# A field attention tower on one core: two PSUM slots used in turn against one region for each kind of product

## The chip, the cores and the metric

One core of a Trainium2 chip runs the whole program. The metric is the device time of one execution in microseconds (us), lower is better. Engines: PE (TensorE), DVE (VectorE), ACT (ScalarE), POOL (GpSimd) and SP (SyncE, which here only issues transfers). Matmuls write to PSUM, which has eight banks of 512 f32 columns.

## The reference

```python
e = stack([tbl_f[ids[:, f]] for f in range(33)], axis=1)      # 512 x 33 x 128
row, col = np.triu_indices(33, k=1)                           # 528 pairs of fields
inner = e[:, row] * e[:, col]                                 # 512 x 528 x 128
fm = relu(einsum('bpd,ad->bpa', inner, attn_W) + attn_b)
scores = einsum('ba,bpa->bp', gnn, fm)
attn = softmax(scores, axis=1)
z = concat([gnn, einsum('bp,bpd->bd', attn, inner) * 100.0])
h = relu(concat([z, gnn]) @ W_top1 + b_top1)                  # 384 -> 512
h = relu(h @ W_top2 + b_top2)                                 # 512 -> 256
y = h @ W_top3                                                # 256 -> 1
```

## The kernel before, in words

The batch of 512 is worked in 4 tiles of 128 rows. POOL gathers the rows of 33 tables (33 indirect transfers a tile) into `rows` and stores them to `rows_dram`; PE transposes them, and ACT copies them into `emb`, with feature on the partitions and, for each batch row, 33 fields and the first 16 again, so that a pair of fields is a product of `emb` with itself shifted by 1 to 16. A quad is four batch rows (one in each group of 32 of the tile): 4 x 528 = 2112 product columns. There are 128 quads in all, 32 a tile; t is the tile, k a body of two quads, n the quad.

For each quad, DVE multiplies (`products`, L346): six shifts into `prod_d` (792 columns), ten into `prod_s` (1320 columns). The direct product `wT x prod_d` runs in f32 (`multiply`, step 0, L662). The split product is made from two parts in f32r: ACT copies `prod_s` to `high` (two halves, L535), DVE subtracts to give `low` (L353), and PE sums w_hi x high, w_hi x low and w_lo x high in PSUM (steps 1 and 2, L669, 330 columns each). An f32 matmul of the source is two matmul instructions in the trace, an f32r one is one. The three results of a quad go in turn to two slots of `ps`, two banks each; ACT empties a slot with a relu into `fm` (L527), after which the slot may be filled again:

```python
slot = (3 * q + j) % 2
wait(pe, s_relu, m - 1)
```

The scores of a quad (`score`, L696) are four matmuls with 32 columns of weights, side by side on the four column groups, for each half of the 528 pairs; their weights are `pick`, loaded by a transfer for each quad from `diag`. They are summed over the tile's quads in `ps_sc`.

PE's order in a quad: direct, (y share), first split step, scores of the quad before, (transposes), second split step. The side work stands in bodies 5 to 13 of a tile: transposes of the next tile from `stage`, a copy of `rows` loaded by SP (L683), and the shares of y for the tile before, 9 batch rows each (L712; stacks of three rows, 99 partitions; DVE multiplies and sums them, L368 and L376). Softmax of the tile before stands in bodies 1 to 3. The five bodies 7 to 11 are a hardware loop on every engine, all other bodies are written out. After the last tile comes a tail: the tower over the first 384 rows, the last softmax, y of the last tile (L783) and the tower over the last 128 rows (L742, L752, L760).

Of the kernel before, what the change touches and what calls it, by code (L numbers as in the profile page):

```python
# [17 lines left out]
BODIES = QUADS // 2  # L18
DIRECT = 6
SPLIT = SHIFTS - DIRECT  # L20
DCOLS = DIRECT * FIELDS
SCOLS = SPLIT * FIELDS
HALF = PAIRS // 2
BANK = 512
STACK = 3
YTRIPLES = 3
YROWS = STACK * YTRIPLES
YCOLS = STACK * FIELDS
YSHARES = -(-TILE // YROWS)
YREST = TILE - (YSHARES - 1) * YROWS  # L30
GROUPS = (YSHARES + 1) // 2

YLOADS = ((GROUPS - 1) * (1 + STACK) + 1 + YREST, (GROUPS - 1) * (1 + STACK))
# [3 lines left out]
SQUARE = FIELDS * FIELDS  # L37
FIRST_SIDE = 5
LAST_SIDE = FIRST_SIDE + GROUPS
REPEATS = 4  # L40
XFIELDS = 4
PRO = 10
SIDE = 2 * GROUPS + 2
# [4 lines left out]
def field_attention_tower(nc, gnn, ids, tables, w1, b1, w2, b2, w3, attn_w, attn_b, out):  # L48
# [6 lines left out]

# [4 lines left out]
    with ExitStack() as ctx:  # L60
# [8 lines left out]
        stage = sb("stage", [128, XFIELDS * DIM])  # L69
        emb = [sb(f"emb{i}", [128, TILE * WIDE]) for i in range(3)]  # L70
        prod_d = sb("prod_d", [128, 2, QUAD * DCOLS])
        prod_s = sb("prod_s", [128, 2, QUAD * SCOLS])
        high = sb("high", [128, 2, QUAD * SCOLS], f32r)
        low = sb("low", [128, 2, QUAD * SCOLS], f32r)
        fm = sb("fm", [128, 2, QUAD * PAIRS])
        gnn_sb = sb("gnn_sb", [128, TILES, DIM])
        gT = sb("gT", [128, BATCH])
        diag = [sb(f"diag{i}", [128, QUADS * QUAD * 32]) for i in range(2)]
        pick = sb("pick", [128, 2, QUAD * 32])
# [13 lines left out]
        yrows = sb("yrows", [YCOLS, 2 * YTRIPLES, DIM])  # L93
        ymat = sb("ymat", [YCOLS, 2 * YTRIPLES, YCOLS])
# [5 lines left out]

        tail_rows = emb[1][0:YCOLS, 0:TSTACKS * DIM].rearrange("p (m d) -> p m d", d=DIM)
        tail_mat = emb[2][0:YCOLS, 0:TSTACKS * YCOLS].rearrange("p (m i) -> p m i", i=YCOLS)
        tail_tmp = prod_s[:, :, 0:TGROUP * YCOLS]
        w1_sb = diag[0][:, 0:3 * HID1].rearrange("p (c n) -> p c n", c=3)
        w2_sb = diag[0][:, 3 * HID1:3 * HID1 + 4 * HID2].rearrange("p (c n) -> p c n", c=4)
        h1 = fm[:, :, :].rearrange("p a n -> p (a n)")[:, 0:4 * BATCH]
        h2 = fm[:, :, :].rearrange("p a n -> p (a n)")[:, 4 * BATCH:6 * BATCH]
        y_sb = ytmp[0:1, :, :].rearrange("p h n -> p (h n)")[:, 0:BATCH]

        ps = ctx.enter_context(nc.psum_tensor("ps", [128, 4, BANK], f32))  # L110
        ps_sc = ctx.enter_context(nc.psum_tensor("ps_sc", [128, 2, BANK], f32))
        ps_y = ctx.enter_context(nc.psum_tensor("ps_y", [128, 2, BANK], f32))

# [5 lines left out]
        s_field = [sem(f"s_field{i}") for i in range(9)]  # L119
        s_rows_out = sem("s_rows_out")  # L120
        s_stage = sem("s_stage")
        s_emb = sem("s_emb")
        s_diag = sem("s_diag")
        s_pick = [sem("s_pick0"), sem("s_pick1")]
        s_split_w = sem("s_split_w")
        s_prod_d = sem("s_prod_d")
        s_prod_s = sem("s_prod_s")
        s_high = sem("s_high")
        s_low = sem("s_low")
        s_main = sem("s_main")  # L130
        s_relu = sem("s_relu")
# [10 lines left out]
        s_square_last = sem("s_square_last")  # L142
# [15 lines left out]
        def segments():  # L158

            for t in range(TILES):  # L160
                for k in range(FIRST_SIDE + 2):
                    yield t, k, 1
                yield t, FIRST_SIDE + 2, GROUPS - 3
                for k in range(LAST_SIDE - 1, BODIES):
                    yield t, k, 1

        def run(eng, body):
            for t, k, n in segments():
                if n == 1:
                    body(t, k, k)  # L170
                else:
                    with eng.Fori(0, n) as i:
                        body(t, k + i, k)

        def wait(eng, s, v):

            if not isinstance(v, int) or v > 0:
                eng.wait_ge(s, v)
# [5 lines left out]
        def side_x(t, k0):  # L184
            return t < TILES - 1 and FIRST_SIDE <= k0 <= LAST_SIDE

        def side_y(t, k0):
            return t > 0 and FIRST_SIDE <= k0 < LAST_SIDE

        def store_square(eng, t, stored):  # L190

            dst = square_dram[t]
            eng.dma_start(dst[:, 0:SHIFTS * FIELDS], folded[:, :]).then_inc(stored, 16)
            eng.dma_start(dst[:, SHIFTS * FIELDS:SQUARE], square[:, SHIFTS * FIELDS:SQUARE]).then_inc(stored, 16)
# [4 lines left out]
        def _(sp):  # L199
# [9 lines left out]
            def pick_load(t, k, q):  # L209

                sp.wait_ge(s_diag, t + 1)
                wait(sp, s_scores, 2 * (BODIES * t + k) + q - 1)
                sp.dma_start(pick[:, q, :], diag[t % 2][:, bass.ds((2 * k + q) * 128, 128)]).then_inc(s_pick[q], 16)

            def side_loads(t, g, h):

                first_group = isinstance(g, int) and g == 0
                last_group = isinstance(g, int) and g == GROUPS - 1

                wait(sp, s_y, YSHARES * t if first_group else YSHARES * t + 2 * g + h - 1)  # L220
                stacked, n = (YREST, 1) if last_group else (STACK, YTRIPLES)
                row = t * TILE + 2 * YROWS * g + YROWS * h
                src = AP(tensor=rows_dram, offset=row * (FIELDS * DIM),
                         ap=[[DIM, stacked * FIELDS], [STACK * FIELDS * DIM, n], [1, DIM]])
                sp.dma_start(yrows[0:stacked * FIELDS, YTRIPLES * h:YTRIPLES * h + n, :], src)\
                    .then_inc(s_yload[h], 16)
                for r in range(stacked):
                    lane = slice(FIELDS * r, FIELDS * (r + 1))
                    src = AP(tensor=square_dram, offset=(row + r) * SQUARE,
                             ap=[[FIELDS, FIELDS], [STACK * SQUARE, n], [1, FIELDS]])  # L230
                    sp.dma_start(ymat[lane, YTRIPLES * h:YTRIPLES * h + n, lane], src).then_inc(s_yload[h], 16)  # L231

            def body(t, k, k0):
                pick_load(t, k, 0)
                if FIRST_SIDE - 1 <= k0 < LAST_SIDE - 1 and t > 0:
                    if k0 == FIRST_SIDE - 1:
                        sp.wait_ge(s_square, t)
                        store_square(sp, t - 1, s_square_out)
                        sp.wait_ge(s_rows_out, 16 * t)
                        sp.wait_ge(s_square_out, 32 * t)  # L240
                    side_loads(t - 1, k - FIRST_SIDE + 1, 0)
                pick_load(t, k, 1)
                if FIRST_SIDE - 1 <= k0 < LAST_SIDE - 2 and t > 0:
                    side_loads(t - 1, k - FIRST_SIDE + 1, 1)
                if FIRST_SIDE - 1 <= k0 < LAST_SIDE and t < TILES - 1:

                    j = k - FIRST_SIDE + 1
                    sp.wait_ge(s_field[j], 16 * group_size(j) * (t + 2))
                    sp.wait_ge(s_xpose, PRO + SIDE * t + 2 * (k - FIRST_SIDE + 1))
                    if k0 == LAST_SIDE - 1:  # L250
                        sp.dma_start(stage[:, 0:DIM], rows[:, FIELDS - 1, :]).then_inc(s_stage, 16)
                    else:
                        sp.dma_start(stage[:, :], rows[:, bass.ds(XFIELDS * (k - FIRST_SIDE + 1), XFIELDS), :]
                                     .rearrange("p f d -> p (f d)")).then_inc(s_stage, 16)

            def last_tile_loads(k):

                if k < STACK:

                    sp.wait_ge(s_rows_out, 16 * TILES)  # L260
                    sp.wait_ge(s_z, YSHARES * (TILES - 2))
                    n = -(-(TILE - k) // STACK)
                    src = AP(tensor=rows_dram, offset=((TILES - 1) * TILE + k) * FIELDS * DIM,
                             ap=[[DIM, FIELDS], [STACK * FIELDS * DIM, n], [1, DIM]])
                    sp.dma_start(tail_rows[FIELDS * k:FIELDS * (k + 1), 0:n, :], src).then_inc(s_tail_rows, 16)
                elif k == STACK:
                    for q in range(2):
                        sp.wait_ge(s_pick[q], 16 * BODIES * (TILES - 1))
                    sp.dma_start(w1_sb, w1.rearrange("(c p) n -> p c n", p=128)).then_inc(s_mlpload, 16)
                else:  # L270
                    sp.dma_start(w2_sb, w2.rearrange("(c p) n -> p c n", p=128)).then_inc(s_mlpload, 16)

            for t in range(TILES):
                for k in range(FIRST_SIDE):
                    body(t, k, k)
                    if t == TILES - 1:
                        last_tile_loads(k)
# [52 lines left out]
        def _(dve):  # L330
# [68 lines left out]
            def body(t, k, k0):  # L399
# [11 lines left out]
                if t > 0 and k0 == 2:  # L411
                    softmax_max(t - 1)
# [404 lines left out]
```

## Time and profile before

| | us |
|---|---|
| median of 3 runs (704.51 to 706.4) | 704.53 |
| profiled execution as a whole | 712.76 |
| its span, first to last instruction | 711.0 |
| PE, DVE, ACT, POOL busy | 655.6, 555.6, 527.5, 204.0 |

Busy times come from the one profiled execution; its span is the base of sums. The end of a matmul in the trace includes the time its last columns take through the array, so starts are read rather than ends. In a timeline row the columns are start, length, engine, line, operation, tiles, shape, count; in brackets stands how long the engine sat idle before it and what released it. PEld is the load of weights, which runs beside the matmuls where it can.

### The profile page before, as it was taken

To read this page: it belongs to the slowest core of one execution; us is meant where nothing else is said; L and a number is where in the kernel's file an instruction comes from. 1 tells how busy PE (TensorE), PEld (TensorE's weight loads), DVE (VectorE), ACT (ScalarE), POOL (GpSimd) and SP (SyncE) were. 2 spreads that over 40 slices of the span, in tenths; PEclk is the share of its full clock that TensorE was granted. 3 is DMA by queue.
4 is the path that set the end of the run, shared out by engine and by line. 5 is a ranking of instruction groups with operands and counts; after the bars stand their busy time and mean duration, and the time that the engine had idled before them with its cause. 6 is when DMAs were issued, how large, how long until landed. Compare 5 with 4: busy or idle time off the path is not lost.

```text
span 711.0 us, 13248 instructions
## 1 busy us (share of the span) xinstructions
PE 655.6 (92%) x4649; PEld 457.4 (64%) x4649; DVE 555.6 (78%) x512; ACT 527.5 (74%) x753; POOL 204.0 (29%) x143
## 2 busy tenths in 40 slices
PE   1239999999999989999999899999999999999987
PEld 0127666566666667776666677776666677776576
DVE  5049887787899878888899878887899899998223
ACT  2338888788988868788988778879988777778501
POOL 6748886000888500002888300000000000010000
PEclk9999999999999999999999999999999999999975
DMA  3241123311111433211111622210035322200120
GB/s 68 54 151 42 46 78 103 120 41 35 49 49 49 169 118 84 77 51 41 46 51 49 216 71 78 83 57 17 16 83 114 114 54 52 51 13 18 37 32 1
DMA packets 67468, 47.63 MB, mean 67 GB/s; under 512 B 25502, under 2 KB 60318, under 8 KB 66911
## 3 DMA queue, kind: packets, MB, share of 16 engines
q1 hardware_dynamic: 62623, 29.72, 15.4%
q0 software_dynamic: 4800, 17.31, 7.9%
q8 instruction: 28, 0.46, 0.3%
q14 instruction: 17, 0.14, 0.1%
HBM read 21.24 MB, written 10.88 MB: 45 GB/s over the span
## 4 chain that ended last, share of the span: by engine, by line
PE 81%; issue 5%; DMA 4%; POOL 4%; ACT 3%; SPq 1%; DVE 1%; ACTq 0%; DVEq 0%
PE ps L669 34%; PE ps L662 19%; PE ps_sc L696 17%; POOL rows L304 4%; PE ps_y L712 4%; DMA stage<-rows 3%; PE ps L683 3%; ACT emb L477 2%; PE ps L742 1%; PE ps_y L783 1%; PE ps_sc L783 1%; PE ps L752 1%; SPq L231 1%; ACT fm L527 1%; DMA square_scratch<-square 0%
## 5 line engine op out<-in xcount | busy, mean ns | idle before, releaser
L527 ACT ACTIVATE fm<-ps,attn_b_sb 128x660 f32<-128x660 f32 (+1 forms) x384 | 321.6, 848 | 110.7 <-PE ps L669 110.0
L353 DVE TENSOR_TENSOR low<-prod_s,high 128x1320 fp32r<-128x1320 f32 x128 | 196.4, 1534 | 81.2 <-ACT high L535 66.9
L304 POOL DMA_INDIRECT rows<-in_tbl_dram,ids_sb x132 | 197.3, 1495 | 190.2 <-DMA stage<-rows 143.0
L346 DVE TENSOR_TENSOR prod_s<-emb 128x1320 f32<-128x1320 f32 (+3 forms) x130 | 195.7, 1506 | 0.0
L662 PE MATMUL ps<-prod_d,wT 128*128 128x396 f32 x512 | 192.6, 499 | 1.3 <-DVE prod_d L346 1.3
L535 ACT ACTIVATE high<-prod_s 128x660 fp32r<-128x660 f32 x256 | 191.8, 750 | 1.8 <-DVE prod_s L346 1.8
L669 PE MATMUL ps<-high,w_hi 128*128 128x330 f32 x512 | 148.6, 371 | 4.4 <-ACT emb L477 1.8
L346 DVE TENSOR_TENSOR prod_d<-emb 128x792 f32<-128x792 f32 (+3 forms) x130 | 125.4, 964 | 33.7 <-ACT emb L477 33.7
L696 PE MATMUL ps_sc<-fm,pick 128*32 128x264 f32 x2048 | 140.5, 392 | 1.0 <-ACT fm L527 1.0
L669 PEld LDWEIGHTS ps<-high,w_hi 128*128 128x128 f32 x512 | 81.8, 191 | 68.8 <-ACT fm L527 32.0
L669 PE MATMUL ps<-low,w_hi 128*128 128x330 f32 x512 | 120.2, 316 | 0.0
L669 PE MATMUL ps<-high,w_lo 128*128 128x330 f32 x512 | 120.1, 316 | 0.0
L662 PEld LDWEIGHTS ps<-prod_d,wT 128*128 128x128 f32 x512 | 92.9, 191 | 38.5 <-issue 2.2
L669 PEld LDWEIGHTS ps<-low,w_hi 128*128 128x128 f32 x512 | 88.2, 190 | 0.0
L669 PEld LDWEIGHTS ps<-high,w_lo 128*128 128x128 f32 x512 | 88.0, 190 | 0.0
L696 PEld LDWEIGHTS ps_sc<-fm,pick 128*32 128x32 f32 x2048 | 53.5, 109 | 50.9 <-issue 23.0
L327 POOL MEMSET emb<- 99x4257 f32 x1 | 3.7, 3656 | 235.0 <-DVE zT L376 235.0
L477 ACT ACTIVATE emb<-ps 128x256 f32 (+3 forms) x60 | 39.6, 662 | 24.0 <-PE ps L638 24.0
L712 PEld LDWEIGHTS ps_y<-ymat,yrows 99*128 99x128 f32 (+1 forms) x258 | 35.9, 192 | 12.8
L638 PE MATMUL ps<-ident,rows 128*128 128x128 f32 x33 | 9.4, 436 | 31.8 <-DMA rows<-in_tbl_dram,ids_sb 31.8
L712 PE MATMUL ps_y<-ymat,yrows 99*128 99x99 f32 (+1 forms) x258 | 35.0, 270 | 0.0
L638 PEld LDWEIGHTS ps<-ident,rows 128*128 128x128 f32 x33 | 5.9, 216 | 35.4 <-DMA rows<-in_tbl_dram,ids_sb 35.4
(64 smaller groups left out, 205.5 us busy)
## 6 DMA issues: line engine op xcount, KB each, us to landing
rows_scratch<-rows POOLq DMA_DIRECT2D x4, 2112.0 KB, 6.9
pick<-diag SPq DMA_DIRECT2D x128, 64.0 KB
yrows<-rows_scratch SPq DMA_DIRECT2D x42, 148.5 KB
stage<-rows SPq DMA_DIRECT2D x24, 256.0 KB, 2.3
rows<-in_tbl_dram,ids_sb POOLq DMA_INDIRECT x132, 2.9
ymat<-square_scratch SPq DMA_DIRECT2D x126, 12.8 KB
emb<-rows_scratch SPq DMA_DIRECT2D x2, 709.5 KB
square_scratch<-square SPq DMA_DIRECT2D x4, 280.5 KB, 2.5
```

Of the source, the lines that this page charges most:

```text
L304: return pool.indirect_dma_start(out=rows[:, f, :], out_offset=None, in_=tables[f], in_offset=bass.IndirectOffsetOnAxis(ap=ids_sb[:, t, f: ...
L346: return nc.vector.tensor_tensor(o, a, b, ALU.mult)
L353: nc.vector.tensor_tensor(low[:, q, :], prod_s[:, q, :], high[:, q, :], ALU.subtract).then_inc(s_low, 1)
L477: return nc.scalar.activation(dst, src, ACT.Copy)
L527: nc.scalar.activation(dst, src, ACT.Relu, bias=attn_b_sb[:, 0:1]).then_inc(s_relu, 1)
L535: nc.scalar.activation(high[:, q, part], prod_s[:, q, part], ACT.Copy).then_inc(s_high, 1)
L638: last = nc.tensor.transpose(ps[:, 2 * (v % 2), c * TILE:(c + 1) * TILE], rows[:, f + c, :], ident[:, :])
L662: last = nc.tensor.matmul(ps[:, 2 * slot + c, 0:2 * DCOLS], wT[:, :], prod_d[:, q, c * 2 * DCOLS:(c + 1) * 2 * DCOLS], start=True, stop=True)
L669: last = nc.tensor.matmul(ps[:, 2 * slot + c, 0:SCOLS], w[:, :], p[:, q, g * SCOLS:(g + 1) * SCOLS], start=(a == 0), stop=(a == 2))
L683: last = nc.tensor.transpose(ps[:, 2 * slot + c, SCOLS:SCOLS + TILE], stage[:, (2 * q + c) * DIM:(2 * q + c + 1) * DIM], ident[:, :])
L696: last = nc.tensor.matmul(ps_sc[32 * g:32 * g + 32, c, 0:HALF], pick[:, q, 32 * g:32 * g + 32], fm[:, q, g * PAIRS + c * HALF:g * PAIRS + ...
L712: last = nc.tensor.matmul(ps_y[:, h, m * YCOLS:m * YCOLS + lanes], yrows[0:lanes, YTRIPLES * h + m, :], ymat[0:lanes, YTRIPLES * h + m, 0: ...
```

## The change

Everything is now written out, without hardware loops, and the work of a quad n is cut in another way:
- The 528 pairs are split into 174 direct and 354 split ones. DVE makes all 2112 columns with one operation into `prod`, two quads ahead of PE.
- PSUM is given out by kind: banks 0 and 1 for the direct product (2 x 348 columns), banks 2 to 4 for the split product (3 x 472), bank 5 for transposes and y, banks 6 and 7 for scores.
- The split product goes pass by pass: w_hi x high, w_lo x high, w_hi x low, each over the three banks. The copy to `high`, `low` and the relu are one instruction each; the direct product has a relu of its own.
- PE's order: direct(n+1), for even n the scores of quads n-2 and n-1, (transposes in even k from 6 to 22, or a y share in nine odd k), split(n).
- Scores read their weights straight from `diag`, which is kept in two halves; the pick loads go. The f32 operands of the direct product and of the scores are now cut in runs of 87 and 118 columns.
- Transposes read `rows` directly, four at a time; the stage copies go, and a tile's gathers wait group by group for the transposes that read the group before.
- A y share has 15 batch rows, with 9 shares a tile instead of 15.

```diff
-DIRECT = 6
-SPLIT = SHIFTS - DIRECT
+XBANKS, XB = 2, 87
+YBANKS, YB = 3, 118
+XPAIRS = XBANKS * XB
+YPAIRS = YBANKS * YB
+AUX = XBANKS + YBANKS
+X_SLOTS = tuple(6 + 2 * j for j in range(XEVENTS))
+Y_SLOTS = (7, 11, 13, 15, 19, 21, 25, 27, 29)
 # DVE
+            def product(n):
...
+                wait(dve, s_xmm, n - 1)
+                wait(dve, s_low, n - 1)
+                products(n, 0, FIELDS).then_inc(s_prod, 1)
+            def low_part(n):
+                dve.wait_ge(s_high, n + 1)
+                wait(dve, s_ymm, n - 1)
...
+            for n in range(ALL):
+                if n + AHEAD < ALL:
+                    product(n + AHEAD)
...
+                if n + 1 < ALL:
+                    low_part(n + 1)
 # ACT
+            def high_part(n):
+                act.wait_ge(s_prod, n + 1)
+                wait(act, s_low, n - 1)
+                wait(act, s_ymm, n - 1)
...
+            def relu_x(n):
+                act.wait_ge(s_xmm, n + 1)
+                wait(act, s_scores, batches_done(n - 4))
...
+            def relu_y(n):
+                act.wait_ge(s_ymm, n + 1)
+                wait(act, s_scores, batches_done(n - 3))
+                nc.scalar.activation(fm_y[:, n % 3, :].rearrange("p (c m) -> p c m", c=YBANKS),
+                                     pp[:, XBANKS:AUX, 0:QUAD * YB], ACT.Relu, bias=attn_b_sb[:, 0:1])\
+                    .then_inc(s_reluy, 1)
+            for n in range(ALL):
+                if n + 1 < ALL:
+                    high_part(n + 1)
+                    relu_x(n + 1)
...
+                relu_y(n)
 # PE
+            def direct(n):
+                pe.wait_ge(s_prod, n + 1)
+                wait(pe, s_relux, n)
+                for c in range(XBANKS):
+                    rhs = AP(tensor=prod, offset=(n % 2) * QUAD * PAIRS + c * XB,
+                             ap=[[2 * QUAD * PAIRS, 128], [PAIRS, QUAD], [1, XB]])
...
+                last.then_inc(s_xmm, 1)
+            def split(n):
+                s, cols = n % 2, QUAD * YB
+                pe.wait_ge(s_high, n + 1)
+                wait(pe, s_reluy, n)
+                for a, (w, p) in enumerate(((w_hi, high), (w_lo, high), (w_hi, low))):
+                    if a == 2:
+                        pe.wait_ge(s_low, n + 1)
+                    for c in range(YBANKS):
+                        last = nc.tensor.matmul(pp[:, XBANKS + c, 0:cols], w[:, :], p[:, s, c * cols:(c + 1) * cols],
+                                                start=(a == 0), stop=(a == 2))
+                last.then_inc(s_ymm, 1)
+            def score(m):
+                pe.wait_ge(s_relux, 2 * m + 2)
+                pe.wait_ge(s_reluy, 2 * m + 2)
...
+            direct(0)
+            for n in range(ALL):
+                if n + 1 < ALL:
+                    direct(n + 1)
+                if n % 2 == 0 and n > 0:
+                    score(n // 2 - 1)
+                if t < TILES - 1 and k in X_SLOTS:
...
+                    transposes(j, AUX)
+                if t > 0 and k in Y_SLOTS:
...
+                    y_multiply(t - 1, Y_SLOTS.index(k))
+                split(n)
+            score(ALL // 2 - 1)
```

## Rows read from the trace of the kernel before

**Rows 1.** The page's busy time: us, share of the span, instructions.
```profile
PE 655.6 (92%) x4649; PEld 457.4 (64%) x4649; DVE 555.6 (78%) x512; ACT 527.5 (74%) x753; POOL 204.0 (29%) x143
```
**Rows 2.** The page's chain that ended last, shares by engine.
```profile
PE 81%; issue 5%; DMA 4%; POOL 4%; ACT 3%; SPq 1%; DVE 1%; ACTq 0%; DVEq 0%
```
**Rows 3.** Timeline, one quad without side work: start, us, engine, line.
```profile
82.24 1.49 PE L662 MATMUL ps<-prod_d,wT 128*128 128x396 f32 x4
82.44 0.81 ACT L527 ACTIVATE fm<-ps,attn_b_sb 128x660 f32<-128x660 f32 x1 [0.68 <-PE ps L669]
83.15 0.75 ACT L535 ACTIVATE high<-prod_s 128x660 fp32r<-128x660 f32 x1
...
84.58 0.60 PEld L696 LDWEIGHTS ps_sc<-fm,pick 128*32 128x32 f32 x16 [0.20 <-issue]
...
85.61 0.57 PE L669 MATMUL ps<-high,w_hi 128*128 128x330 f32 x2
...
86.02 0.46 PE L669 MATMUL ps<-low,w_hi 128*128 128x330 f32 x2
...
86.32 0.47 PE L669 MATMUL ps<-high,w_lo 128*128 128x330 f32 x2
...
86.62 1.49 PE L662 MATMUL ps<-prod_d,wT 128*128 128x396 f32 x4
...
86.82 0.81 ACT L527 ACTIVATE fm<-ps,attn_b_sb 128x660 f32<-128x660 f32 x1 [0.68 <-PE ps L669]
```
**Rows 4.** Timeline, one quad with y share and transposes.
```profile
290.29 1.49 PE L662 MATMUL ps<-prod_d,wT 128*128 128x396 f32 x4
...
291.61 0.81 PE L712 MATMUL ps_y<-ymat,yrows 99*128 99x99 f32 x6
...
294.33 0.20 PEld L683 LDWEIGHTS ps<-ident,stage 128*128 128x128 f32 x2 [0.42 <-issue]
...
295.53 0.83 PE L662 MATMUL ps<-prod_d,wT 128*128 128x396 f32 x2
```
**Rows 5.** Groups by line and shape: busy us, mean ns of one | idle before.
```profile
L527 ACT ACTIVATE fm<-ps,attn_b_sb 128x660 f32<-128x660 f32 x256 | 208.0, 812 | 110.2 <-PE ps L669 110.0
...
L535 ACT ACTIVATE high<-prod_s 128x660 fp32r<-128x660 f32 x256 | 191.8, 750 | 1.8 <-DVE prod_s L346 1.8
...
L346 DVE TENSOR_TENSOR prod_s<-emb 128x1320 f32<-128x1320 f32 x86 | 131.3, 1527 | 0.0
...
L527 ACT ACTIVATE fm<-ps,attn_b_sb 128x792 f32<-128x792 f32 x128 | 117.6, 919 | 0.5 <-PE ps L662 0.5
...
L346 DVE TENSOR_TENSOR prod_d<-emb 128x792 f32<-128x792 f32 x86 | 84.0, 977 | 0.0
```
**Rows 6.** Timeline, PE waiting for a copy of ACT; gathered rows stored.
```profile
120.66 0.62 ACT L477 ACTIVATE emb<-ps 128x256 f32 x1
...
121.33 0.30 PEld L669 LDWEIGHTS ps<-high,w_hi 128*128 128x128 f32 x2 [0.72 <-ACT emb L477]
121.33 0.57 PE L669 MATMUL ps<-high,w_hi 128*128 128x330 f32 x2
...
121.74 0.47 PE L669 MATMUL ps<-low,w_hi 128*128 128x330 f32 x2
121.79 0.58 POOL L325 DMA_DIRECT2D rows_scratch<-rows  x1 [2.33 <-DMA rows<-in_tbl_dram,ids_sb]
```
**Rows 7.** Who waited for whom: us in total, times, longest.
```profile
PE ps L683 <- DMA stage<-rows: 5.4, 3, 2.3
```
**Rows 8.** Timeline of the opening.
```profile
46.17 1.31 ACT L477 ACTIVATE emb<-ps 128x512 f32<-128x512 f32 x2 [4.18 <-PE ps L638]
...
54.69 0.75 PE L669 MATMUL ps<-low,w_hi 128*128 128x330 f32 x2
...
55.24 0.75 PE L669 MATMUL ps<-high,w_lo 128*128 128x330 f32 x2
...
55.79 1.64 PE L662 MATMUL ps<-prod_d,wT 128*128 128x396 f32 x4
```
**Rows 9.** Timeline, the last scores.
```profile
667.08 1.10 PE L696 MATMUL ps_sc<-fm,pick 128*32 128x264 f32 x16 [0.99 <-ACT fm L527]
...
668.23 0.61 ACT L540 ACTIVATE scores<-ps_sc 128x528 f32<-128x528 f32 x1 [1.30 <-PE ps_sc L696]
```

More of the change, by code:

```diff
@@ L68, in field_attention_tower @@
         rows = sb("rows", [128, FIELDS, DIM])
-        stage = sb("stage", [128, XFIELDS * DIM])
         emb = [sb(f"emb{i}", [128, TILE * WIDE]) for i in range(3)]
[L71 to L75, printed above, removed]
+        prod = sb("prod", [128, 2, QUAD * PAIRS])
+        high = sb("high", [128, 2, YCOLS], f32r)
+        low = sb("low", [128, 2, YCOLS], f32r)
+        fm_x = sb("fm_x", [128, 4, XCOLS])
+        fm_y = sb("fm_y", [128, 3, YCOLS])
         gnn_sb = sb("gnn_sb", [128, TILES, DIM])
         gT = sb("gT", [128, BATCH])
-        diag = [sb(f"diag{i}", [128, QUADS * QUAD * 32]) for i in range(2)]
-        pick = sb("pick", [128, 2, QUAD * 32])
+        diag = [sb(f"diag{h}", [128, QUADS // 2 * 128]) for h in range(2)]
         wn = sb("wn", [128, DIM])
@@ L156, in field_attention_tower @@
         s_out = sem("s_out")
[L158 to L173, printed above, removed]
         def wait(eng, s, v):
-            if not isinstance(v, int) or v > 0:
+            if v > 0:
                 eng.wait_ge(s, v)
@@ L182, in group_size, with x_count, y_count, batches_done @@
             return min(XFIELDS, FIELDS - XFIELDS * j)
[L184 to L194, printed above, removed]
+        def x_count(t, k):
+            return PRO + XEVENTS * min(t, TILES - 1) + (sum(s < k for s in X_SLOTS) if t < TILES - 1 else 0)
+        def y_count(t, k):
+            return YEVENTS * (t - 1) + sum(s < k for s in Y_SLOTS) if t > 0 else 0
+        def batches_done(n):
+            return n // 2 + 1 if n >= 0 else 0
         block = ctx.enter_context(nc.Block())
@@ L207, in _, with store_square @@
                 sp.dma_start(b2_sb[:, :], b2.rearrange("(c p) -> p c", p=128)).then_inc(s_mlpload, 16)
[L209 to L222, printed above, removed]
-                src = AP(tensor=rows_dram, offset=row * (FIELDS * DIM),
[L224 to L227, printed above, removed]
+            def store_square(t):
+                sp.wait_ge(s_square, t + 1)
+                dst = square_dram[t]
+                sp.dma_start(dst[:, 0:SHIFTS * FIELDS], folded[:, :]).then_inc(s_square_out, 16)
+                sp.dma_start(dst[:, SHIFTS * FIELDS:SQUARE], square[:, SHIFTS * FIELDS:SQUARE]).then_inc(s_square_out, 16)
+                sp.wait_ge(s_square_out, 32 * (t + 1))
@@ new lines, in y_loads @@
+            def y_loads(t, j):
+                h = j % 2
+                wait(sp, s_y, YEVENTS * t + j - 1 if j >= 2 else YEVENTS * t)
+                row = t * TILE + YROWS * j
+                full = YTRIPLES if j < YEVENTS - 1 else YREST // STACK
+                rest = 0 if j < YEVENTS - 1 else YREST % STACK
+                src = AP(tensor=rows_dram, offset=row * (FIELDS * DIM),
+                         ap=[[DIM, STACKED], [STACKED * DIM, full], [1, DIM]])
+                sp.dma_start(yrows[:, YTRIPLES * h:YTRIPLES * h + full, :], src).then_inc(s_yload[h], 16)
+                if rest:
+                    src = AP(tensor=rows_dram, offset=(row + STACK * full) * (FIELDS * DIM),
+                             ap=[[DIM, rest * FIELDS], [1, DIM]])
+                    sp.dma_start(yrows[0:rest * FIELDS, YTRIPLES * h + full, :], src).then_inc(s_yload[h], 16)
+                for r in range(STACK):
@@ L228, in side_loads @@
                     lane = slice(FIELDS * r, FIELDS * (r + 1))
+                    n = full + (r < rest)
                     src = AP(tensor=square_dram, offset=(row + r) * SQUARE,
@@ L283, in _ @@
[L283 to L284 removed]
+            store_square(t)
             sp.wait_ge(s_tail_zero, 1)
@@ new lines, in _ @@
+            dve.wait_ge(s_copied, PRO - 2)
+            for n in range(AHEAD):
+                products(n, 0, early)
+            dve.wait_ge(s_copied, PRO)
+            dve.wait_ge(s_emb, REPEATS)
+            for n in range(AHEAD):
+                products(n, early, FIELDS - early).then_inc(s_prod, 1)
+            low_part(0)
+            for n in range(ALL):
+                t, k = n // QUADS, n % QUADS
+                if n + AHEAD < ALL:
+                    product(n + AHEAD)
+                if t > 0 and k == 1:
@@ L691, in score @@
-            def score(n, q, first, last_quad):
-                pe.wait_ge(s_relu, 3 * n + 3)
-                for c in range(2):
-                    for g in range(QUAD):
-                        last = nc.tensor.matmul(ps_sc[32 * g:32 * g + 32, c, 0:HALF],
-                                                pick[:, q, 32 * g:32 * g + 32],
-                                                fm[:, q, g * PAIRS + c * HALF:g * PAIRS + (c + 1) * HALF],
-                                                start=first, stop=last_quad)
+            nc.tensor.transpose(pp[:, 0, 0:128], wn[:, :], ident[:, :])
@@ new lines, in _, with transposes @@
+            for t in range(TILES):
+                last = nc.tensor.transpose(pp[:, 1, t * 128:(t + 1) * 128], gnn_sb[:, t, :], ident[:, :])
+            last.then_inc(s_xpose, 1)
+            def transposes(j, bank):
+                for c in range(group_size(j)):
+                    last = nc.tensor.transpose(pp[:, bank, c * TILE:(c + 1) * TILE], rows[:, XFIELDS * j + c, :],
+                                               ident[:, :])
+                last.then_inc(s_xpose, 1)
+            for j in range(XEVENTS):
+                pe.wait_ge(s_field[j], 16 * group_size(j))
+                if j >= 2:
+                    pe.wait_ge(s_copied, j)
+                transposes(j, XBANKS + j % 2)
@@ new lines, in score @@
+            def score(m):
+                t, k = 2 * m // QUADS, 2 * m % QUADS
+                if t > 0 and k == 0:
+                    pe.wait_ge(s_sc_out, t)
+                pe.wait_ge(s_diag, 2 * t + 2 * k // QUADS + 1)
+                pe.wait_ge(s_relux, 2 * m + 2)
+                pe.wait_ge(s_reluy, 2 * m + 2)
+                for n in (2 * m, 2 * m + 1):
+                    kk, first, end = n % (QUADS // 2), n % QUADS == 0, n % QUADS == QUADS - 1
+                    for bank, fm, pairs, banks, b in ((SCX, fm_x, XPAIRS, XBANKS, XB), (SCY, fm_y, YPAIRS, YBANKS, YB)):
+                        slots = 4 if bank == SCX else 3
+                        for g in range(QUAD):
+                            rhs = AP(tensor=fm, offset=(n % slots) * QUAD * pairs + g * b,
+                                     ap=[[slots * QUAD * pairs, 128], [QUAD * b, banks], [1, b]])
+                            last = nc.tensor.matmul(
+                                pp[32 * g:32 * g + 32, bank, 0:pairs].rearrange("p (c i) -> p c i", c=banks),
+                                diag[n % QUADS * 2 // QUADS][:, kk * 128 + 32 * g:kk * 128 + 32 * g + 32], rhs,
+                                start=first, stop=end)
```

529 lines of the change are left out of this document (190 added, 339 removed).

## The prediction

> **What bounds the kernel now.** I read four views. The busy shares [rows 1] show PE at 92%, DVE 78%, ACT 74%. The chain that ended last [rows 2] is 81% PE. So the price of the change has to be read from PE's own timetable, and the view for that is the timeline of one quad without side work [rows 3]. It repeats every 4.38 us (82.24 to 86.62). In it the four direct instructions (a matmul in f32 is two instructions) take 1.33, the split ones come in pairs 0.30 to 0.31 apart, so 0.152 each for 330 columns, twelve of them 1.83, and from the first weights of the scores (84.58) to the first split matmul that starts late (85.61 plus 0.10, see below) are 1.12. 1.33 + 1.83 + 1.12 + about 0.1 at the start of the scores is 4.38. PE waits for almost nothing, because the split product goes through two halves of PSUM in turn: while ACT empties one, PE fills the other. A quad with y and transposes takes 5.23 [rows 4], 0.85 more.
>
> **Durations for the new instructions.** All are scaled from rows with the same engine and operands.
> - ACT relu: 660 columns 0.812, 792 columns 0.919 [rows 5], so 0.81 to 0.83 ns a column and about 0.26 fixed. The new relu_x (696) is 0.84, relu_y (1416) 1.44. The copy to high takes 0.750 for 660, so 1.38 for 1416. Behind each other on ACT they start 0.1 before the last ended (82.44 + 0.81 against 83.15 [rows 3]).
> - DVE: 1320 columns 1.527, 792 columns 0.977 [rows 5]: 1.04 ns a column and 0.15. The one product (2112) is 2.35, low (1416) 1.63.
> - PE direct: 396 columns come every 0.333, so 348 every 0.293 and four 1.17 (before 1.33). PE scores: 528 columns in all as before, 0.88 of streaming a quad, and 0.24 around them [rows 3], which is now paid once in two quads. PE split: nine matmuls of 472 columns. 330 columns take 0.1375 at full clock and came every 0.152. If the surplus of 0.0145 is a fixed one, 472 columns take 0.211 and nine 1.90; if it grows with the columns, 0.217 and 1.955; if it has to do with weight loads that a longer matmul hides, 0.20 and 1.80. The trace of before has no second width in this type at full clock, so I take the middle, S = 1.90, and keep both ends.
>
> A rule on this: the Trainium skill ("TensorE: Matmul & The Clock Gate", Back-to-back issue gap) has warm matmuls start N/2.4 + 2.5 ns apart. The direct rows agree (0.333 for 792 cycles), the split rows do not (0.152 against 0.140). By the rule S would be 1.79, and the estimate of this text about 12 us lower.
>
> **Sums by engine.** A pair of quads costs PE 2 x (1.17 + 1.90) + 1.76 + 0.24 = 8.1 against 8.76 before; ACT 2 x (0.74 + 1.34 + 1.28) = 6.7 against 7.1; DVE 2 x 3.96 = 7.9 against 7.5 (the product now waits for low's end, so nothing overlaps). By PE's sum alone the change saves 0.6 a pair.
>
> **The wait that the change adds.** The split product of a quad now fills three banks in three passes, and one relu_y empties all three. split(n) waits for relu_y(n-1), and the scores of a batch wait for it too. Between split(n-1) and split(n) PE has only direct(n+1), 1.17. Two delays are needed. From the end of a stream to the start of the relu: the last pair of split matmuls starts at 86.32, the next stream at 86.62, the relu at 86.82 [rows 3], so 0.20. From the end of an ACT instruction to PE: the copy of emb ended at 121.28, the waiting weights started at 121.33, and the first two matmuls took 0.41 instead of 0.31 because their weights were not loaded ahead [rows 6], so 0.06 + 0.10.
> - Quad with odd n: S ends, 0.20, relu_y 1.44, 0.16, S again: 1.80 + S = 3.70. The direct product lies inside the 1.80 and PE stands still for 0.63.
> - Quad with even n: S ends, 0.20 + 1.44 + 0.06, then the scores of two quads 1.76 + 0.24, then S: 3.70 + S = 5.60. The direct product here needs relu_x of the quad before it, which ACT ends 0.20 + 1.34 + 1.28 + 0.84 = 3.66 after the split before last; with 0.16 it starts 0.12 late and is still done before relu_y.
> - The pair: 9.30, a quad 4.65 against 4.38.
> DVE's part stays under it: low(n+1) starts when high(n+1) is there, 2.97 into the pair; product, low and product follow, the last done at 10.95, two before direct(n+4) asks for it at 13.1. What is queued behind the waiting PE instructions (split, then the next direct product) is what ACT waits for next, so the delays close a ring and add up in full. With a y share DVE has 7.92 + 0.67 + 0.66 less overlap = 9.1 in a pair that then lasts 9.8.
>
> **Side work.** Four transposes at 0.065 (two weight loads in 0.20, of which one takes about 0.14 [rows 4]) and a change of shape, 0.35, are on PE's path in 27 even quads: 9.5. Their emb copy is hidden, since relu_y comes 0.9 later. A y share is ten instructions at 0.108 (six in 0.81 with one of 0.27 [rows 4]), 1.08; in an odd quad 0.63 of it fills the standstill, so about 0.50 x 27 = 13.5. The repeats of emb (0.71 each, twelve) delay relu_y only where no y stands beside them, softmax's exponential (0.73) stands ahead of a relu_y three times: together 5. The pick loads and the stage copies go; PE waited 5.4 for stage in all [rows 7], and the y loads start when square is stored, some 14 us into a tile, and are needed at about 34, so SP's queue hides them: a share issues four transfers (the last of a tile five), nine shares in place of fifteen, and no pick load stands between them. In the last tile the tower's weights and the tail's rows stand on SP between shares 1 and 2; what they wait for (the last transposes, the y of the tile before) is long past. The gathers of tile 1 end near 122 as before (their rows are stored at 121.79 [rows 6]), the last transposes need them at 163. If this cover were gone, each late group would cost PE its wait, as the stage copy did.
>
> **Start and end.** Before, quad 0 was split by 55.79 [rows 8]. After, the last emb copy ends at 47.48 as before, the rest of the first product (4 x 16 x 21 elements, 1.55) at 49.1, direct(0) at the low clock (four of 696 cycles, 0.58 each) at 51.5, relu_x(0) at 52.5, direct(1) at 54.9, and nine split matmuls that begin at the low clock (330 columns every 0.275 [rows 8], which is 1.2 GHz; 472 every 0.393) end at about 57.5. The tail from the last score to the end is 711.0 - 668.1 = 42.9 (the last scores stream until about 668.05 and are copied from 668.23 [rows 9]; 668.1 is taken); the copy is now two instructions, 0.25 more.
>
> **The sum.** 57.5 + 3.7 (quad 1) + 63 x 9.30 = 585.9, + 9.5 + 13.5 + 5 = 675.1; last relu_y and scores 3.5: 678.6; tail 43.2: 721.8 against a span of 711.0 in this execution (712.8 as a whole). The median of the runs shown is 704.53, so by the ratio 1.0152 I expect 715.
>
> **Rivals.**
> - Evacuation is hidden after all and PE's sum decides. Pair 8.15; the y shares cost their full 1.1. 721.8 - 63.5 x 1.15 + 16 = 665, median 659. For it relu_y would have to be through in 1.17 - 0.36 = 0.81; the rows give 1.44, and no row has ACT faster. Chance 0.08. This is the case on the other side in full.
> - The longer matmuls hide the surplus: S = 1.80, pair 9.10, span 709.1, median 702.7: no change to a trace of a gain. The point from which the chain costs nothing is a pair of 9.13, S = 1.815. Chance 0.15.
> - The operands cut in runs of 87 and 118 columns stream more slowly than the contiguous ones of before. 10% on the scores is 0.18 a pair, 11 us, median 726; more would be worse. Nothing in the trace shows a streaming operand with gaps. Chance 0.12.
> - DVE becomes the bound: its product at 2.35 and low at 1.63 are a mere extrapolation from 1320, and 8% more makes the y pairs 9.8. It would then cost 5 to 15 us more, 720 to 730. Chance 0.05.
> - My forecast, the chain through relu_y with S between 1.83 and 1.955: own range 705 to 724. Chance 0.60.
>
> Of the rules, the Trainium skill ("Perfetto Trace Analysis", Optimizing Scalar/DVE Operations) says that grouping into larger operations can improve throughput if the engine is saturated, and that breaking them up may help where Scalar or Vector cause bubbles elsewhere. Here ACT is not saturated (74% [rows 1]); the rows side with the second half.
>
> **Chances and range.** 0.3% of 704.5, 2.1 us, is what a measurement of this kernel can tell. Faster: 0.08, half of the 0.15, and 0.04 for a chain whose delays I took too long: 0.20. Same: 0.10. Slower: 0.70. The range leaves out the first rival and the worst of the third: 701 to 730.
>
> **What the profile of after would show.** Split matmuls of 472 every 0.21. relu_y 1.44 long, starting 0.20 after each split stream. PE idle about 0.45 after each direct product in odd quads, released by the relu; odd quads 3.7 and even 5.6 long. ACT near 72%, PE under 90%. It is wrong if the direct product and relu_y turn out to overlap with split(n), if no idle time of PE is released by relu_y, or if the pair is under 9.1.

## The result and the profile after

The changed kernel takes 727.1 us (median of 4 runs, 726.83 to 733.19), the kernel before 705.38 beside it. The ratio is 1.0324, with a 95% interval of 1.0274 to 1.0373: slower by 3.2%. I had forecast slower, 715 with a range of 701 to 730. Sign and range held, the size did not: forecast +1.5%, measured a little over twice that. The profiled executions took 733.19 and 712.76 as a whole, spans 731.4 and 711.0, so 20.4 apart where the prediction's sum has 10.8. The tail of every kernel here runs at one of two clock levels, which are worth 6 to 9 us (last section): both medians are of the high level, both profiled executions of the low one, so an experiment's runs are set against the changed kernel's 727 at the high level and 733 at the low one.

The first view is the page's busy time; it answers to [rows 1].
```profile
PE 639.7 (87%) x4265; PEld 448.2 (61%) x4265; DVE 558.2 (76%) x346; ACT 503.6 (69%) x478; POOL 201.0 (27%) x143
```
PE and ACT have less work, DVE 2.6 us more, and the span is 20.4 longer: no engine's own work explains the loss. The chain that ended last, against [rows 2]:
```profile
PE 61%; ACT 20%; issue 8%; DVE 6%; POOL 4%; DMA 1%; DVEq 0%; ACTq 0%
PE pp L597 30%; PE pp L616 15%; ACT fm_y L486 15%; PE pp L584 5%; PE pp L630 4%; POOL rows L271 4%; DVE low L319 3%; ACT high L473 3%; DVE prod L300 3%; PE pp L565 2%; PE pp L702 2%; PE pp L661 1%; PE pp L671 1%; ACT fm_x L479 1%; DMA rows<-in_tbl_dram,ids_sb 0%
```
PE fell from 81% to 61% and ACT rose from 3% to 20%, of which 15 are one line, L486, which is relu_y. The direct product (L584), 19% before by the same view, is at 5%: it now runs beside relu_y, which is longer.

Groups by line and shape (busy us, mean ns of one), against [rows 5]:
```profile
L300 DVE TENSOR_TENSOR prod<-emb 128x2112 f32<-128x2112 f32 x126 | 296.9, 2357 | 10.3
L319 DVE TENSOR_TENSOR low<-prod,high 128x1416 fp32r<-128x1416 f32 x128 | 208.5, 1629 | 83.7 <-ACT high L473 83.3
...
L486 ACT ACTIVATE fm_y<-pp,attn_b_sb 128x1416 f32<-128x1416 f32 x128 | 184.4, 1441 | 132.7 <-PE pp L597 132.0
...
L473 ACT ACTIVATE high<-prod 128x1416 fp32r<-128x1416 f32 x128 | 176.7, 1381 | 1.7 <-DVE prod L300 1.7
L479 ACT ACTIVATE fm_x<-pp,attn_b_sb 128x696 f32<-128x696 f32 x128 | 106.7, 834 | 2.9 <-PE pp L584 2.9
```
All five durations are those forecast (2.35, 1.63, 1.44, 1.38, 0.84).

The timetable of two quads without side work, odd and then even, answers to [rows 3] (start, us, engine, line):
```profile
195.19 1.34 PE L584 MATMUL pp<-prod,wT 128*128 128x348 f32 x4
195.39 1.44 ACT L486 ACTIVATE fm_y<-pp,attn_b_sb 128x1416 f32<-128x1416 f32 x1 [2.31 <-PE pp L597]
196.73 1.38 ACT L473 ACTIVATE high<-prod 128x1416 fp32r<-128x1416 f32 x1
196.95 0.52 PEld L597 LDWEIGHTS pp<-high,w_hi 128*128 128x128 f32 x3 [0.98 <-issue]
196.98 0.88 PE L597 MATMUL pp<-high,w_hi 128*128 128x472 f32 x3 [0.44 <-ACT fm_y L486]
...
197.70 0.81 PE L597 MATMUL pp<-high,w_lo 128*128 128x472 f32 x3
...
198.34 0.81 PE L597 MATMUL pp<-low,w_hi 128*128 128x472 f32 x3
...
198.99 1.42 PE L584 MATMUL pp<-prod,wT 128*128 128x348 f32 x4
199.19 1.44 ACT L486 ACTIVATE fm_y<-pp,attn_b_sb 128x1416 f32<-128x1416 f32 x1 [0.35 <-PE pp L597]
```
```profile
200.78 0.50 PE L616 MATMUL pp<-fm_x,diag 128*32 128x174 f32 x8 [0.37 <-ACT fm_y L486]
201.07 0.80 PE L616 MATMUL pp<-fm_y,diag 128*32 128x354 f32 x8
201.66 0.51 PE L616 MATMUL pp<-fm_x,diag 128*32 128x174 f32 x8
201.96 0.81 PE L616 MATMUL pp<-fm_y,diag 128*32 128x354 f32 x8
202.69 0.92 PE L597 MATMUL pp<-high,w_hi 128*128 128x472 f32 x3
203.45 0.82 PE L597 MATMUL pp<-high,w_lo 128*128 128x472 f32 x3
204.11 0.81 PE L597 MATMUL pp<-low,w_hi 128*128 128x472 f32 x3
204.75 0.46 PE L584 MATMUL pp<-prod,wT 128*128 128x348 f32 x1
```
Read it as a ring: a split stream ends at 195.19 (where the direct product starts), relu_y starts 0.20 later, ends at 196.83, and only then come the weights of the next split product, though the direct product streamed out near 196.36. The odd quad lasts 3.80 (195.19 to 198.99), the even one 5.76 (198.99 to 204.75), and so on through the whole kernel: the starts of relu_y over its 128 quads are 3.79 and 5.76 apart wherever no side work stands. The pair is 9.55, against 8.76 before.

Waits (us in total, times, longest). In the kernel before, the matmuls of scores and split products waited 1.0 and 0.7 for a relu in all; in the changed one:
```profile
PE pp L616 <- ACT fm_y L486: 28.1, 64, 1.6
...
PE pp L597 <- ACT fm_y L486: 17.6, 37, 1.6
```
64 batches of scores and the split products of odd quads without a y share waited for relu_y, some 0.45 each beside what the drain of the direct product covers.

### The profile page after: what moved, and what is told of

It is laid out like the page before. It is cut to its first block, busy times and chain, and to the rows that moved or that the text cites. A ratio compares the mean times of both kernels' runs of the same rounds, so it can differ in the third digit from the quotient of the medians.

```text
span 731.4 us, 10747 instructions
## 1 busy us (share of the span) xinstructions
PE 639.7 (87%) x4265; PEld 448.2 (61%) x4265; DVE 558.2 (76%) x346; ACT 503.6 (69%) x478; POOL 201.0 (27%) x143
## 4 chain that ended last, share of the span: by engine, by line
PE 61%; ACT 20%; issue 8%; DVE 6%; POOL 4%; DMA 1%; DVEq 0%; ACTq 0%
PE pp L597 30%; PE pp L616 15%; ACT fm_y L486 15%; PE pp L584 5%; PE pp L630 4%; POOL rows L271 4%; DVE low L319 3%; ACT high L473 3%; DVE prod L300 3%; PE pp L565 2%; PE pp L702 2%; PE pp L661 1%; PE pp L671 1%; ACT fm_x L479 1%; DMA rows<-in_tbl_dram,ids_sb 0%
## 5 line engine op out<-in xcount | busy, mean ns | idle before, releaser
L300 DVE TENSOR_TENSOR prod<-emb 128x2112 f32<-128x2112 f32 (+2 forms) x130 | 301.8, 2323 | 48.3 <-ACT emb L431 37.9
L486 ACT ACTIVATE fm_y<-pp,attn_b_sb 128x1416 f32<-128x1416 f32 x128 | 184.4, 1441 | 132.7 <-PE pp L597 132.0
L319 DVE TENSOR_TENSOR low<-prod,high 128x1416 fp32r<-128x1416 f32 x128 | 208.5, 1629 | 83.7 <-ACT high L473 83.3
L584 PE MATMUL pp<-prod,wT 128*128 128x348 f32 x512 | 177.3, 469 | 3.5 <-DVE prod L300 2.4
L473 ACT ACTIVATE high<-prod 128x1416 fp32r<-128x1416 f32 x128 | 176.7, 1381 | 1.7 <-DVE prod L300 1.7
L597 PE MATMUL pp<-high,w_hi 128*128 128x472 f32 x384 | 115.0, 407 | 17.6 <-ACT fm_y L486 17.6
L584 PEld LDWEIGHTS pp<-prod,wT 128*128 128x128 f32 x512 | 94.6, 191 | 44.9 <-issue 14.2
L479 ACT ACTIVATE fm_x<-pp,attn_b_sb 128x696 f32<-128x696 f32 x128 | 106.7, 834 | 2.9 <-PE pp L584 2.9
L597 PE MATMUL pp<-high,w_lo 128*128 128x472 f32 x384 | 103.9, 378 | 0.0
L597 PE MATMUL pp<-low,w_hi 128*128 128x472 f32 x384 | 103.6, 378 | 0.0
L616 PE MATMUL pp<-fm_y,diag 128*32 128x354 f32 x1024 | 103.0, 459 | 0.0
L616 PE MATMUL pp<-fm_x,diag 128*32 128x174 f32 x1024 | 64.5, 315 | 28.1 <-ACT fm_y L486 28.1
L597 PEld LDWEIGHTS pp<-low,w_hi 128*128 128x128 f32 x384 | 72.2, 188 | 10.8
```

Of the source, the lines that this page charges most:

```text
L300: return nc.vector.tensor_tensor(o, a, b, ALU.mult)
L319: nc.vector.tensor_tensor(low[:, s, :].rearrange("p (c g i) -> p c g i", c=YBANKS, g=QUAD), src, high[:, s, :].rearrange("p (c g i) -> p c ...
L473: nc.scalar.activation(high[:, s, :].rearrange("p (c g i) -> p c g i", c=YBANKS, g=QUAD), src, ACT.Copy).then_inc(s_high, 1)
L479: nc.scalar.activation(fm_x[:, n % 4, :].rearrange("p (c m) -> p c m", c=XBANKS), pp[:, 0:XBANKS, 0:QUAD * XB], ACT.Relu, bias=attn_b_sb[: ...
L486: nc.scalar.activation(fm_y[:, n % 3, :].rearrange("p (c m) -> p c m", c=YBANKS), pp[:, XBANKS:AUX, 0:QUAD * YB], ACT.Relu, bias=attn_b_sb ...
L584: last = nc.tensor.matmul(pp[:, c, 0:QUAD * XB].rearrange("p (g i) -> p g i", g=QUAD), wT[:, :], rhs, start=True, stop=True)
```

## The experiments

The theory: relu_y over all three banks stands between two split products, and between a split product and the scores, so a pair is two split products, two relus with their delays, and the scores. Rivals: PE's own work got longer; the number or order of instructions is what costs; DVE sets the pace. To compare periods I read the starts of DVE's product or of relu_y through each trace; all quad times below are of stretches without side work. Ratios are against the kernel of before on the same chip.

**Bank by bank, three relus.** The part "pass by pass with one relu" undone.
```diff
+                for c in range(YBANKS):
+                    wait(pe, s_reluy, YBANKS * (n - 1) + c + 1)
+                    for a, (w, p) in enumerate(((w_hi, high), (w_lo, high), (w_hi, low))):
...
+                    last.then_inc(s_ymm, 1)
```


> The split product goes bank by bank (all three passes of a bank, then the next) and each bank has a relu of its own, which frees it alone; all else as in the changed kernel. Theory (a quad is split, then relu_y over all three banks, then split again: 1.92 + 0.20 + 1.44 + 0.22 = 3.79 in odd quads and 5.76 in even ones): two of the three relus now run beside the split product, odd quads fall to about 3.1 and even ones to about 5.5 (the scores still wait for the last relu, and ACT has 3.7 a quad), pair about 8.75 instead of 9.55, time 675 to 690. Rival one (the loss lies in PE's own work: longer f32r matmuls, operands in runs): the pair stays at 9.5, 720 or more. Rival two (ACT's three instructions cost as much as they free): 700 to 710.

Measured 688.95, ratio 0.967 (0.960 to 0.974): faster than the kernel of before and than the changed one. Pair 8.60. In the timeline of PE, the odd quad and the one place where a relu is still waited for:
```profile
172.13 0.50 PE L618 MATMUL pp<-fm_x,diag 128*32 128x174 f32 x8 [0.18 <-ACT fm_y L488]
...
176.09 1.34 PE L586 MATMUL pp<-prod,wT 128*128 128x348 f32 x4
177.00 0.64 PE L599 MATMUL pp<-high,w_hi 128*128 128x472 f32 x1
```
The split product follows the direct one with no idle time; only the scores wait, 0.18 here and 14.8 in all over 37 waits, most of it beside side work. PE's instructions are the same in kind and number as in the changed kernel, so the first rival falls, and three relus on ACT (busy 79%) cost less than they free, so the second falls in this form.

**A shorter relu_y.** `relu_y` writes `fm_y[:, n % 3, 0:2 * QUAD * YB]` from two of the three banks and leaves out the third; `fm_y` is zeroed once at the start.


> Leaves out work: relu_y covers two of the three banks, so 944 columns instead of 1416, and a third of the split features stays zero. PE's work is the same. Theory: relu_y is 0.39 shorter, and since it stands wholly on the path, every quad without y is 0.39 shorter: pair 8.77 instead of 9.55, some 50 us, of which the y shares take back about 9 because less standstill covers them: 682 to 690. Rival (PE's sum or DVE sets the pair): no change, 725.

Measured 694.95, ratio 0.975 (0.968 to 0.982), 5 us above the expected band. The band was reckoned from the median of 727, and all four runs have the low level of the tail; at that level the spans are 692.5 and 731.4, 39 us less (50 less 9 had been expected). ACT's rows:
```profile
176.07 1.05 ACT L488 ACTIVATE fm_y<-pp,attn_b_sb 128x944 f32<-128x944 f32 x1 [2.31 <-PE pp L599]
177.02 1.38 ACT L475 ACTIVATE high<-prod 128x1416 fp32r<-128x1416 f32 x1
...
179.47 1.05 ACT L488 ACTIVATE fm_y<-pp,attn_b_sb 128x944 f32<-128x944 f32 x1 [0.34 <-PE pp L599]
...
184.83 1.05 ACT L488 ACTIVATE fm_y<-pp,attn_b_sb 128x944 f32<-128x944 f32 x1 [2.31 <-PE pp L599]
```
3.40 and 5.36: relu_y is 0.394 shorter and both quads are 0.39 and 0.40 shorter. The whole of relu_y is on the path. ACT, DVE and PE are otherwise the same, so nothing else set the pair.

**Scores one quad later.**
```diff
-                if n % 2 == 0 and n > 0:
+                if n % 2 == 1 and n > 1:
                     score(n // 2 - 1)
```


> The scores of quads n-3 and n-2 stand in the odd quad n instead of those of n-2 and n-1 in the even one, so they wait for no relu that is not long done, and the first softmax steps stand one quad later. Theory: in odd quads direct and scores cover relu_y, 1.17 + 2.05 + 1.95 = 5.15; even quads become like the odd ones of before, 3.79; pair 8.95 instead of 9.55, 38 us; y shares now stand where nothing is left to cover them and cost 1.1 instead of 0.45 (15 more), transposes stand in the standstill (8 less): 693 to 700. Rival (relu_y is not what the scores wait for): no change, 725.

Measured 712.68 (703.94 to 713.52 in ten runs), ratio 1.000 (0.995 to 1.006). The runs lie in two clusters, both above the expected 693 to 700; at the high level of the tail they are 703.9 to 705.0 against the changed kernel's 727, 23 us less. So the rival falls, but the gain is smaller than expected. The pair is 9.12, not 8.95: the even quad is 3.81 as expected, the odd one 5.32 instead of 5.15.
```profile
174.90 1.39 PE L584 MATMUL pp<-prod,wT 128*128 128x348 f32 x4
...
176.22 0.50 PE L616 MATMUL pp<-fm_x,diag 128*32 128x174 f32 x8
...
178.13 0.92 PE L597 MATMUL pp<-high,w_hi 128*128 128x472 f32 x3
```
From the direct product to the scores are 1.32, not 1.17: where nothing is waited for, the change from full weights to those of 32 columns costs 0.15 by itself. In the changed kernel it lay in the standstill. The y shares cost 1.10 to 1.12 each, as expected.

**Both.** The two edits together.


> Relu and split bank by bank and scores later, both. Theory: nothing of relu_y is left on PE's path, PE's own sum decides, pair 2 x (1.17 + 1.92) + 1.78 + 0.3 = 8.3; with full y shares and transposes 660 to 670, below the kernel of before (705). Rival (DVE, 7.94 a pair and 9.07 with a y share, or ACT, 7.4, become the ring): pair 8.7 or more, 680 to 690.

Measured 669.35 (668.76 to 669.8), ratio 0.939 (0.933 to 0.945). All its runs have the high level of the tail, and eight of the thirteen beside it the low one; at the high level it is 5% faster than the kernel of before (705.2 to 706.3 beside it) and 8% than the changed one (727). The busy line, and the one wait for a relu_y that is left:
```profile
PE 618.5 (93%) x4265; PEld 435.0 (65%) x4265; DVE 559.7 (84%) x346; ACT 541.9 (81%) x734; POOL 207.8 (31%) x143
```
```profile
PE pp L618 <- ACT fm_y L488: 0.8, 1, 0.8
```
By the starts of DVE's product, early quads run at 4.01 each, which is product plus low on DVE, until the head start of the other engines is spent; later pairs are 4.34 + 4.01 = 8.35, PE's sum. This is the best version of the study.

**The kernel of before without loops.** The five looped bodies written out.


> The kernel of before with the five looped bodies written out, nothing else: this part of the change alone. In the trace of before the quads of the looped bodies last 5.23 to 5.24, and those written out beside them the same. Theory: within 0.3% of before, 703 to 707. Rival (loop control or the registers in the waits cost time that the change gave back elsewhere): 1 us or more faster a tile, 700 or less.

Measured 710.39 beside 708.41, ratio 1.004 (0.999 to 1.009), above the expected 703 to 707 in every run (the lowest is 709.15). There is no gain, so the rival falls; at the high level of the tail its seven runs lie at 709.2 to 711.2 and the seven beside them at 703.9 to 708.4, so a loss of some 3 us is likely, though the interval does not exclude none. Its quads last 4.38 to 4.39 and 5.22 to 5.25 as before. The three waits for a stage copy, which remain in it, were longer in the profiled execution (quads of 8.7 and 9.5, where the kernel before has 5.8 and 8.0), and with the quads right behind them they make 6.8 of the 7.0 between the two spans; why they were longer stays open.

**Order alone.** Bank by bank, but one relu over all three.


> The changed kernel with the split product bank by bank but still one relu over all three. Theory: the order of the nine matmuls is of no weight while one relu waits for all of them and all of them wait for it: 725 to 729. Rival (it is the pass order with the same weights three times in a row that costs or saves weight loads): off by 3 us or more.

Measured 730.11, ratio 1.029 (1.018 to 1.040). Two of the four runs have each level of the tail, 725.0 and 726.0 high, 734.3 and 735.0 low, so the median between them, 1 above the band, says little; at each level the runs are within 2 us of the changed kernel's. The pair is 9.54, and PE waits for relu_y as often and as long as in the changed kernel (28.1 and 17.6). The order has no weight of its own.

**Three relus alone.** Pass order kept, each relu frees its bank for the first pass.


> The changed kernel with its pass order, but three relus, each of which frees its bank for the first pass. Theory: the first pass can start one or two matmuls earlier (about 0.1 a quad), but ACT has 0.32 more work a quad, which makes relu_x late for the next direct product in even quads; no gain worth the name, 722 to 735. Together with the run in bank order it tells whether order or number of relus matters, or only both. Rival (a bank freed early is enough): 700 to 710.

Measured 748.93 (744.68 to 752.9), ratio 1.059 (1.049 to 1.070), so slower than the changed kernel and 14 above the band: the mechanism was foreseen, its price was not. A tile lasts 165.1 against 159.9; the plain pairs make half of that, the y shares and the repeats of `emb` the rest. The pair is 9.71. The rows, PE and ACT:
```profile
200.44 1.48 PE L600 MATMUL pp<-high,w_hi 128*128 128x472 f32 x3
...
203.27 1.76 ACT L488 ACTIVATE fm_y<-pp,attn_b_sb 128x472 f32<-128x472 f32 x3
...
203.54 1.42 PE L586 MATMUL pp<-prod,wT 128*128 128x348 f32 x4 [0.33 <-ACT fm_x L479]
```
The first pass starts at 200.44, one microsecond after the direct product (199.44) as hoped, but then takes 1.3 for three matmuls, the second and third behind their relus. And the next direct product waits for relu_x, which ACT reaches late because three relus take 0.3 more. Order and number of relus are worth nothing each alone (9.54, 9.71); together they give 8.60.

**Scores in every quad.**


> The changed kernel with scores of one quad in every quad, so without the batches of two. Theory: every quad is now split, relu_y, scores, split: 1.93 + 0.20 + 1.44 + 0.12 + 0.89 + 0.27 = 4.85 against 4.78 on average, 9 us slower, 734 to 739; the y shares still fall in the standstill. Rival (scores in batches give nothing): 725 to 729.

Measured 761.64, ratio 1.076 (1.066 to 1.085), 23 above the band; some 6 of that are the low level of the tail, which all four runs have. The plain quad is 4.87 against 4.85 expected. PE's wait in every quad:
```profile
204.15 0.50 PE L616 MATMUL pp<-fm_x,diag 128*32 128x174 f32 x8 [0.44 <-ACT fm_y L486]
```
My statement on the y shares was wrong: here y stands behind scores that have already waited for relu_y, so no standstill is left to cover it, and it costs 1.1 instead of 0.45. 127 x (4.87 - 4.78) = 11 and 24 x 0.65 = 16 make 27 of the 28.5 between the spans (759.9 and 731.4). Batches of two are therefore worth some 28 us in this design, 16 by the standstill that they leave in odd quads for the y shares and 11 by the plain quads.

## Why the prediction was wrong in size

The mechanism was right in each step: the ring through relu_y; the direct product inside its shadow; odd and even quads of different length; PE idle behind relu_y; DVE below the pace; stage, gathers and y loads hidden; the start (57.5 forecast, 57.76 measured) and the stretch from the last split to the end (46.7 forecast, 46.4 measured, so the tail too). The first rival (evacuation hidden) was refuted by the rows and came true only when both waits were taken away. The second (S = 1.80) fell: matmuls of 472 columns came every 0.213 to 0.218. The third (operands in runs) fell: the direct product's instructions, in runs of 87, came every 0.29, and 528 score columns took 0.89 against 0.88. The fourth (DVE) fell for this kernel; DVE's 4.01 a quad sets the pace only in the early quads of the version with both edits.

The step that failed is the sum of the pair, "The pair: 9.30", which measured 9.55. Its terms, as read above:

| term | forecast | odd | even |
|---|---|---|---|
| end of stream to relu_y | 0.20 | 0.20 | 0.20 |
| relu_y | 1.44 | 1.44 | 1.44 |
| end of relu_y to the first weights | 0.06 | 0.12 | 0.12 |
| weights ahead of the stream (odd) | 0.10 | 0.11 | |
| scores and changes of weights (even) | 2.00 | | 2.05 |
| split stream S | 1.90 | 1.93 | 1.95 |

Together 0.26 a pair, over 63.5 pairs 16.5 us. The delay from ACT to PE is nearly half of it, and it was avoidable: I took 0.06 from one row in which PE waits for a copy of `emb` [rows 6], while the row that I quoted for the tail is one in which PE waits for a relu, the case in question. That relu started at 666.12:
```profile
666.12 0.81 ACT L527 ACTIVATE fm<-ps,attn_b_sb 128x660 f32<-128x660 f32 x1 [1.33 <-PE ps L669]
```
It ended at 666.93, and the weights of the scores came at 667.05 [rows 9 have the matmuls], 0.12 later, their first matmul 0.14 later. All 101 waits of PE for relu_y in the changed kernel show these two delays (0.11 to the weights, 0.14 to the matmul). The difference is not one between a copy and a relu. In the kernel before, the split product waits for a copy of `emb` 20 times: ten times the first matmul comes 0.05 after the copy's end, and these ten are the quads of the hardware loop, where my row lies; the other ten, in written-out bodies, have 0.14. With the loop written out and nothing else changed, all 19 such waits have 0.14, and the ten quads of the former loop last 4.97 instead of 4.91 to 4.92 where no stage copy is waited for:
```profile
120.53 0.62 ACT L476 ACTIVATE emb<-ps 128x256 f32<-128x256 f32 x1
121.29 0.54 PE L668 MATMUL ps<-high,w_hi 128*128 128x330 f32 x2 [0.18 <-ACT emb L476]
```
So the forecast took the delay of a looped body for a kernel without loops. That is not the whole rule: three relus in written-out bodies of the kernel before also release PE after 0.05, and what decides in general stays open. S lay inside the bounds I gave (1.80 to 1.955), close to the end that I did not choose.

The side work was set too dear by 6.2 and hid part of this, so that the result lies inside my range is in part luck (at my price for the side work it would have been near 733): quads 1 to 127 took 627.2 in all, of which 605.4 are plain ones (64 x 3.79 + 63 x 5.76), so 21.8 against my 28. A y share cost 0.45 instead of 0.50, and the short last share of each tile nothing; four transposes cost 0.37 (0.35 forecast), but the last group has only one; the repeats and softmax cost about 2 instead of 5. Taken together: plain quads 605.4 against 589.6 is +15.8 (16.5 less the rounding of the single quad and of 5.76 + 3.79), side work -6.2, start +0.3, end -0.3, in all +9.6, which is 731.4 - 721.8. The medians are 1.3 further apart than the profiled executions: between the levels of the tail's clock lie 6.2 us in the changed kernel and 8.2 in the kernel before.

What made so small an error count double is the form of the sum. The forecast of +10.8 is the difference between two numbers of 600, and the change ran one ring 127 times: 0.13 a quad, 3% of a quad, was larger than the forecast effect. The chances (0.70 slower) and the range allowed for it, the point did not: it took the middle of S and the lower of two delays.

Of the rules, the one that Scalar instructions should be broken up where they cause bubbles elsewhere (the Trainium skill, "Perfetto Trace Analysis", Optimizing Scalar/DVE Operations) held, but only with the order of PE's passes changed too: broken up alone, 748.93; with bank order, 688.95. The Trainium skill's gap of N/2.4 + 2.5 ns for an isolated matmul ("TensorE: Matmul & The Clock Gate", Back-to-back issue gap) would be 199 ns at 472 columns; the trace has 213 to 218. By my own sum that rule would have moved the forecast by 14 us (127 quads of 0.11), not by the 12 that I wrote.

## What to carry to other kernels

Merging evacuations into one instruction saves work on an engine that has time, and puts the whole of it, with two delays of 0.2 and 0.12 to 0.23, between a producer and its next use of the same PSUM. Before merging, add up the ring (stream, delay, relu, delay) and compare it with what PE has to do meanwhile; if PE falls short, either free the banks one at a time in the order in which they are finished, or put work there that needs nothing recent, as the later scores do. When a ring runs a hundred times, take each delay from several rows of the same kind of producer, consumer and loop form as in the new kernel, since an error of 0.06 us, 127 times, is 8 us.

## What the runs showed of the hardware

- The tail runs at one of two clock levels, the same program either way, and this splits the runs in two clusters. The stretches in the last 25 us (PE busy, PEld, DVE, ACT, POOL, granted clock, DMA share, GB/s), first of the kernel of before, then of the one with both edits:
```profile
686.00:711.00 25.00, 20.48 (x96) 19.52 (x95) 9.12 (x11) 2.45 (x7) 0.00 (x0) 0.56 0.00 1
```
```profile
642.50:667.50 25.00, 18.02 (x126) 16.02 (x124) 10.10 (x12) 3.14 (x9) 0.00 (x0) 0.86 0.07 8
```
0.56 of full speed is mostly the 1.2 GHz level. In the first, 16 y matmuls of the tail take 3.57, in the second 1.93. In both, PE stood idle for about 1.8 before the y matmuls of the tail, so the idle time alone does not tell which level comes. The ten runs of the kernel with later scores lie at 703.9 to 705.0 (four) and 712.6 to 713.5 (six), the kernel of before at 704 to 708 and 712 to 716: some 8 us, more than the 0.3% I had assumed as what can be told. The profiled executions of the kernel before and of the changed one had the low level, which is why their spans compare and why both lie above their medians.
- An f32r matmul takes more than one column a cycle of 2.4 GHz: 330 columns came every 0.152 (0.1375 and 14 ns on top), 472 every 0.213 to 0.218 (0.197 and 16 to 21 ns). Two widths do not decide whether the surplus is fixed. The f32 instructions, at two cycles a column, show 2 to 3 ns: 396 columns every 0.332 to 0.333, 348 every 0.292.
